# A layer-norm and gating pass run inside the last steps of an edge pass

## What was changed

The first pass of `route` moves into `edges`. `pipeline` takes a function `beside` that runs at the end of each step of an engine's program. From step 220 on, VectorE takes one batch of four node tiles a step (residual, statistics, moments), scales it at the end of the step after, and ScalarE and TensorE norm, transpose and gate it at the end of the step after that. The odd tiles' residual is added by GpSimd. The residual rows come through the score buffer `L` (four batches of four tiles) instead of a tensor of their own, and go from there to the output. The transposes use one bank of the score PSUM tensor `p_row`, the gate scores the other. The stores of the normed rows and of the output move ahead of the loads of the experts' weights. The choice of experts is made for all 49 tiles at once instead of in three parts.

```diff
-PARTS = ((0, 3 * BY), (3 * BY, 6 * BY), (6 * BY, 7 * BY))
+PARTS = ((0, NODE_TILES),)
...
+def pipeline(eng, steps, stages, un=UN, beside=None):
+        if beside is not None and i == 0:
+            beside(c)
...
+FT = 4
+FBATCHES = -(-NODE_TILES // FT)
+LAST_SUM = SUM - 1
+DIVISORS = {219: (0, 24), 223: (24, 32), 225: (32, 36), 227: (36, 40), 229: (40, 44), 231: (44, 48), 232: (48, NODE_TILES)}
+TAKEN = {b: 220 + b if b < 11 else 221 + b for b in range(FBATCHES)}
+
+
+def final_tiles(step):
+
+    return 2 * (step - LAST_SUM + 1) - (EB - 1)
...
+        x_words = L[:, :, :, :, :].rearrange("p a n h c -> p (a n h c)")
+        xT_words = locals_[:, :, :].rearrange("p a e -> p (a e)").bitcast(F32)
+        inv = apart[:, 0:NODE_TILES * H].rearrange("p (t h) -> p t h", h=H)
+        root_of, over_root = apart[:, NODE_TILES * H:NODE_TILES * (H + 1)], apart[:, NODE_TILES * (H + 1):NODE_TILES * (H + 2)]
+        mv = x_words[:, 4 * FT * D:4 * FT * D + 2 * NODE_TILES].rearrange("p (t n) -> p t n", n=2)
+        stats = x_words[:, 4 * FT * D + 2 * NODE_TILES:4 * FT * D + 2 * NODE_TILES + 6 * FT].rearrange("p (t n) -> p t n", n=6)
...
+                for n, (a, z) in enumerate(DIVISORS.values()):
+                    pool.wait_ge(inverted, n + 1)
+                    for t in range(a, z):
+                        own = acc[:, t, :, 0:C]
+                        nc.gpsimd.tensor_tensor(own, own, inv[:, t, :].unsqueeze(2).to_broadcast([P, H, C]), ALU.mult
+                                                ).then_inc(divided, 1)
+                        if t % 2:
+                            pool.wait_ge(back[t // FT % 4], 16 * (t // FT // 4 + 1))
+                            pool.wait_ge(divided, t + 1)
+                            to = x_row(t).rearrange("p (h c) -> p h c", c=C)
+                            nc.gpsimd.tensor_tensor(to, to, own, ALU.add).then_inc(odd_added, 1)
...
+                sp.wait_ge(scored, LIVE)
+                for b in range(4):
+                    load_kept(b)
+                for b in range(FBATCHES):
+                    store_residual(b)
+                    if b >= 1:
+                        store_normed(b - 1)
+                    if b >= 1 and b + 3 < FBATCHES:
+                        sp.wait_ge(residual_kept[(b - 1) % 4], 16 * ((b - 1) // 4 + 1))
+                        load_kept(b + 3)
+                store_normed(FBATCHES - 1)
+                for at in (NOWHERE, NOWHERE + P):
+                    sp.dma_start(d["out"][at:at + P, :], x_row(NODE_TILES - 1)).then_inc(residual_kept[0], 16)
+                for i in range(4):
+                    sp.wait_ge(residual_kept[i], 16 * (len(range(i, FBATCHES, 4)) + 2 * (i == 0)))
...
+                def invert(c):
+                    a, z = DIVISORS[c]
+                    assert z <= final_tiles(c)
+                    v.wait_ge(summed, 2 * LIVE)
+                    v.wait_ge(added, 2 * (c - LAST_SUM) + 2)
+                    own = inv[:, a:z, :]
+                    step(nc.vector.tensor_scalar(own, acc[:, a:z, :, C:C + 1].rearrange("p t h a -> p t (h a)"), 1e-16, None, ALU.add))
+                    nc.vector.reciprocal(own, own).then_inc(inverted, 1)
+
+                def take_batch(b):
+                    v.wait_ge(back[b % 4], 16 * (b // 4 + 1))
+                    for t in batch(b):
+                        if t % 2 == 0:
+                            v.wait_ge(divided, t + 1)
+                            to = x_row(t).rearrange("p (h c) -> p h c", c=C)
+                            nc.vector.tensor_tensor(to, to, acc[:, t, :, 0:C], ALU.add).then_inc(even_added, 1)
+                        else:
+                            v.wait_ge(even_added, evens(t))
+                            step(nc.vector.bn_stats(stats[:, (t - 1) % FT, :], x_row(t - 1)))
+                            v.wait_ge(odd_added, odds(t + 1))
+                            last = nc.vector.bn_stats(stats[:, t % FT, :], x_row(t))
+                    if batch(b)[-1] % 2 == 0:
+                        v.wait_ge(even_added, evens(batch(b)[-1] + 1))
+                        last = nc.vector.bn_stats(stats[:, batch(b)[-1] % FT, :], x_row(batch(b)[-1]))
+                    step(last)
+                    for t in batch(b):
+                        last = nc.vector.bn_aggr(mv[:, t, :], stats[:, t % FT, :])
+                    step(last)
+                    nc.vector.tensor_scalar(mv[:, tiles_of(b), 1], mv[:, tiles_of(b), 1], EPS, None, ALU.add).then_inc(sqrt_ready, 1)
+
+                def scale_batch(b):
+                    v.wait_ge(sqrt_done, b + 1)
+                    step(nc.vector.reciprocal(over_root[:, tiles_of(b)], root_of[:, tiles_of(b)]))
+                    nc.vector.scalar_tensor_tensor(mv[:, tiles_of(b), 0], mv[:, tiles_of(b), 0], -1.0, over_root[:, tiles_of(b)],
+                                                   ALU.mult, ALU.mult).then_inc(n_scaled, 1)
+
+                def take_nodes(c):
+                    if c in DIVISORS:
+                        invert(c)
+                    for b in range(FBATCHES):
+                        if TAKEN[b] == c:
+                            take_batch(b)
+                    for b in range(FBATCHES):
+                        if TAKEN[b] + 1 == c:
+                            scale_batch(b)
...
+                                     (1 - SUM, live(add(1)))], GROUPS, beside=take_nodes)
+                v.wait_ge(gate_in, 32)
+                v.wait_ge(gated, NODE_TILES)
+                nc.vector.tensor_tensor(acc[:, 0:NODE_TILES, :, :].rearrange("p t h c -> p t (h c)")[:, :, D:DL],
+                                        p_row[:, 1, 0:NODE_TILES * EXPERTS].rearrange("p (t e) -> p t e", e=EXPERTS),
+                                        bgb[:, :].unsqueeze(1).to_broadcast([P, NODE_TILES, EXPERTS]), ALU.add)
...
+                def root(b):
+                    act.wait_ge(sqrt_ready, b + 1)
+                    nc.scalar.activation(root_of[:, tiles_of(b)], mv[:, tiles_of(b), 1], ACT.Sqrt).then_inc(sqrt_done, 1)
+
+                def norm(t):
+                    act.wait_ge(n_scaled, t // FT + 1)
+                    nc.scalar.activation(acc_words(t)[:, 0:D], x_row(t), ACT.Identity, bias=mv[:, t, 0:1],
+                                         scale=over_root[:, t:t + 1]).then_inc(normed, 1)
+
+                def copy_turned(t):
+                    act.wait_ge(n_turned, t + 1)
+                    wait(act, gated, t - 3)
+                    nc.scalar.activation(xT_row(t), p_row[:, 0, 0:D], ACT.Copy).then_inc(turned_copied, 1)
+
+                def norm_nodes(c):
+                    for b in range(FBATCHES):
+                        if TAKEN[b] + 1 == c:
+                            root(b)
+                    for b in range(FBATCHES):
+                        if TAKEN[b] + 2 == c:
+                            for t in batch(b):
+                                norm(t)
+                                if t > batch(b)[0]:
+                                    copy_turned(t - 1)
+                            copy_turned(batch(b)[-1])
...
+                def turn_row(t):
+                    pe.wait_ge(normed, t + 1)
+                    wait(pe, turned_copied, t)
+                    for h in range(KD):
+                        last = nc.tensor.transpose(p_row[:, 0, h * P:(h + 1) * P],
+                                                   acc_words(t)[:, h * P:(h + 1) * P], s["ident"][:, :])
+                    last.then_inc(n_turned, 1)
+
+                def gate(t):
+                    pe.wait_ge(turned_copied, t + 1)
+                    for h in range(KD):
+                        last = nc.tensor.matmul(p_row[:, 1, t * EXPERTS:(t + 1) * EXPERTS], xT_row(t)[:, h * P:(h + 1) * P], wg[:, h, :],
+                                                start=(h == 0), stop=(h == KD - 1))
+                    last.then_inc(gated, 1)
+
+                def gate_nodes(c):
+                    for b in range(FBATCHES):
+                        if TAKEN[b] + 2 == c:
+                            if b == 0:
+                                pe.wait_ge(gate_in, 32)
+                                pe.wait_ge(rectified, 2 * LIVE)
+                            for t in batch(b):
+                                turn_row(t)
+                                if t > batch(b)[0]:
+                                    gate(t - 1)
+                            gate(batch(b)[-1])
...
-                for t in range(RT):
-                    if t % BY == 0:
-                        pool.wait_ge(inverted, t // BY + 1)
-                    nc.gpsimd.tensor_tensor(sums(t), sums(t), inv[:, t, :].unsqueeze(2).to_broadcast([P, H, C]), ALU.mult
-                                            ).then_inc(divided, 1)
...
-                    v.wait_ge(gated, z)
-                    step(nc.vector.tensor_tensor(g1[:, at, :], scores(a, z).rearrange("p (t e) -> p t e", e=EXPERTS), bgb[:, :].unsqueeze(1).to_broadcast([P, z - a, EXPERTS]),
```

(126 more changed lines are left out.)

24 lines of the change are left out of this document (7 added, 17 removed).

## The computation

```python
def gat(x, edge_index, edge_attr, W_l, b_l, W_r, b_r, att, bias):   # N=6250, D=256, H=8, C=32
    x_l = (x @ W_l + b_l).reshape(n, H, C); x_r = (x @ W_r + b_r).reshape(n, H, C)
    src, dst = edge_index
    g = leaky_relu(x_r[dst] + x_l[src], 0.2)
    alpha = einsum('ehc,hc->eh', g, att) + log(edge_attr)[:, None]
    ex = exp(alpha - segment_max(alpha, dst)[dst])
    denom = segment_sum(ex, dst)
    out = segment_sum(x_l[src] * (ex / (denom[dst] + 1e-16))[..., None], dst)
    return out.reshape(n, H * C) + bias

def ffn(x, Wg, bg, W1, b1, W2, b2):                                 # 8 experts, top 2, hidden 512
    scores = x @ Wg + bg
    mask = one_hot(top_k(scores, 2)).sum(-2)
    h = gelu(einsum('td,edh->teh', x, W1) + b1)
    y = einsum('teh,ehd->ted', h, W2) + b2
    return einsum('ted,te->td', y, mask)

x = x + gat(layernorm(x), (src, dst), edge_weight, ...)
x = x + ffn(layernorm(x), ...)
```

## Baseline

| what | value |
|---|---|
| measured time, median of 3 | 1861.45 us (1860.49 to 1862.51) |
| profiled execution | 1861.59 us, span 1859.6 us |
| busy share of the span | PE 91%, PEld 78%, DVE 77%, ACT 67%, POOL 69% |
| last scoring of a group (L849) begins | 1283.37 us |
| last sum into `acc` (L954) begins | 1322.90 us |
| first instruction of `route` begins | 1323.67 us |
| granted TensorE clock, 1300 to 1320 / 1320 to 1340 / 1340 to 1400 us | 1.00 / 0.64 / 0.50 |
| PE busy in the same stretches | 14.17 of 20 / 2.75 of 20 / 56.76 of 60 us |

### Profiler output for the unedited kernel

One profiled execution on the slowest core, in us unless ns is written; L12 is line 12 of the kernel. 1 busy time (PEld: TensorE's weight loads), 2 busy tenths in 40 slices (PEclk: granted clock), 3 DMA queues, 4 the chain that ended last, 5 costly groups with the idle time before them and its releaser, 6 DMA issues. The chain is left out here.

```text
span 1859.6 us, 36215 instructions
## 1 busy us (share of the span) xinstructions
PE 1701.3 (91%) x9397; PEld 1450.1 (78%) x9398; DVE 1438.6 (77%) x2718; ACT 1248.3 (67%) x3160; POOL 1284.7 (69%) x1335
## 2 busy tenths in 40 slices
PE   5785789999999999999999999998497799999998
PEld 3674578888878888888878788786396799999998
DVE  7684589999999999999999999998778433333343
ACT  3353489999999999999999999998470133232322
POOL 4776777777777777777777777772335576766775
PEclk9898899999999999999999999999757899999999
DMA  6788688887788888788888887882584244444444
GB/s 229 170 265 259 209 243 240 244 243 238 238 240 244 238 242 245 236 239 239 243 239 240 239 246 233 240 238 86 168 272 164 69 75 68 73 68 73 68 73 51
DMA packets 214750, 359.16 MB, mean 193 GB/s; under 512 B 44061, under 2 KB 103879, under 8 KB 214456
## 3 DMA queue, kind: packets, MB, share of 16 engines
q1 hardware_dynamic: 150392, 208.33, 34.8%
q0 software_dynamic: 63072, 147.92, 33.4%
q10 hardware_dynamic: 1120, 1.05, 0.2%
HBM read 302.77 MB, written 54.40 MB: 192 GB/s over the span
## 5 line engine op out<-in xcount | busy, mean ns | idle before, releaser
L769 POOL DMA_INDIRECT rows<-left_rows,idx x880 | 841.7, 956 | 269.2 <-issue 264.2
L1099 PE MATMUL p_row<-rights,hotT 128*128 128x256 f32 x1760 | 504.4, 368 | 55.6 <-DMA rows<-left_rows,idx 38.3
L1101 PE MATMUL p_row<-rows,ident 128*128 128x256 f32 x1760 | 529.0, 382 | 0.0
L1162 PE MATMUL p_gain<-W,hots 128*128 128x264 f32 x1760 | 471.5, 392 | 9.4 <-DVE acc L954 7.9
L1099 PEld LDWEIGHTS p_row<-rights,hotT 128*128 128x128 f32 x1760 | 322.3, 192 | 130.6 <-issue 82.3
L1162 PEld LDWEIGHTS p_gain<-W,hots 128*128 128x128 f32 x1760 | 324.5, 190 | 80.1 <-issue 17.7
L989 ACT ACTIVATE L<-p_row 128x512 f32<-128x512 f32 x440 | 259.3, 589 | 124.9 <-PE p_row L1101 123.3
L925 DVE TENSOR_TENSOR W<-rows,p_weights 128x1024 f32<-128x1024 f32 x220 | 267.1, 1214 | 49.0 <-PE p_gain L1162 46.6
L1616 ACT ACTIVATE e_hT<-e_ph,b_column 128x128 f32<-128x128 f32 x420 | 119.7, 368 | 267.5 <-PE e_ph L1641 267.5
L1059 ACT ACTIVATE far<-iota_row,dl 128x128 f32<-128x128 f32 x880 | 299.2, 391 | 0.0
L834 DVE TENSOR_TENSOR L<-L,p_weights 128x1024 f32<-128x1024 f32 x220 | 266.4, 1211 | 27.0 <-ACT L L989 27.0
(11 more groups left out here) (241 smaller groups left out, 1886.4 us busy)
## 6 DMA issues: line engine op xcount, KB each, us to landing
rights<-right_rows SPq DMA_DIRECT2D x440, 256.0 KB
locals<-item_locals SPq DMA_DIRECT2D x110, 256.0 KB, 3.8
rows<-left_rows,idx POOLq DMA_INDIRECT x880
right_rows<-p_parts SPq DMA_DIRECT2D x49, 256.0 KB
w<-in_L_ffn_W SPq DMA_DIRECT2D x16, 512.0 KB, 6.1
left_rows<-p_y SPq DMA_DIRECT2D x49, 132.0 KB
kept_rows<-X SPq DMA_DIRECT2D x7, 896.0 KB, 4.6
X<-kept_rows SPq DMA_DIRECT2D x7, 896.0 KB, 10.1
```

What stands on the lines that cost most here:

```text
L769: nc.gpsimd.indirect_dma_start(out=rows[:, g.slot(RINGS), n, :], out_offset=None, in_=d["left"][:, :], in_offset=bass.IndirectOffsetOnAxis ...
L1099: nc.tensor.matmul(to, hotT[:, g.slot(2), i, :], rights[:, g.slot(2), n, part * D:(part + 1) * D], start=(part == 0), stop=False)
L1101: last = nc.tensor.matmul(to, s["ident"][:, :], rows[:, g.slot(RINGS), i, 0:D], start=False, stop=True)
L1162: last = nc.tensor.matmul(p_gain[:, n, 0:D + H], hots[:, g.slot(2), i, :], W[:, g.slot(2), i, :, :].rearrange("p h c -> p (h c)"), start=( ...
```

## Measured

New time over old: 1.0493, so slower.

The changed kernel takes 1952.96 us (median of 8 runs, 1950.99 to 1956.7), the kernel before 1861.13 us (1859.45 to 1863.22): a ratio of 1.0493, with a 95% interval of 1.0481 to 1.0504. It is slower by 92 us. In the profiled executions the spans are 1952.3 and 1859.6 us, 92.7 us apart, and the placement of the nodes begins at 1507.09 instead of 1413.90 us, 93.2 us later. So the whole difference arises ahead of the placement, whose own tiles follow one another every 0.69 us as before.

The account below looks back on a forecast made before the run. A ring of waits between engines binds: eleven steps 151 us, lighter steps 16, tails 10 take the last gate from 1286 to 1463; choice 18 delays placement 78 us. With part of a clock loss, 1950 us, 8 in 10 between 1898 and 2000.

Parts of the forecast that it names:

- the ring: End of edge pass: VectorE's scales, ScalarE's norms, TensorE's turns, gates and next products run in a circle without overlap, 13.7 us against 2.9.
- The length of a turn: Edge pass steps: products and sums 3.8 us, VectorE's batch 4.8, norms, copies, handoffs and last gate about 5, together 13.7 us.
- The steps ahead of them: Edge pass, ahead of the eleven full steps: two lighter steps, 16 us.
- the tail behind them: Behind the eleven full steps: two tails, 10 us, bringing the last gate to about 1463 us.
- eight products: End of the edge pass before: TensorE makes eight products in 2.05 us in a step.
- The clock: TensorE busy for 40% of a turn may lose its clock, some 4 us a turn more, counted in part.
- The first pass is bound by VectorE: First pass before: bound by VectorE, an add of 0.49 and statistics of 0.41 us for each of 49 tiles.
- The start of the placement before: Kernel before: placement begins 40 tiles of 0.96 us, some 39 us, before 1442, at about 1403 us.
- The single choice: Between last gate and placement: one choice over all tiles instead of three, the count and the sums add some 18 us.
- the 78 us of delay: Start of the placement: near 1481 us in the changed kernel, 78 us later than before.
- The 11 us or so added for the clock: Edge pass steps: the counted part of some 4 us a turn for TensorE's lower clock.
- The way to the other side: Edge pass steps: norms and gates run under VectorE's sums, 7 us a step, 1852 us; faster by over 0.2% had 0.08.

## Review

### Why the prediction was right, and where its steps missed

The forecast was 1950 us, slower with a chance of 0.90, in a range of 1898 to 2000 us. The kernel took 1952.96 us, 1.0493 times the time before (1.0481 to 1.0504). That the number came out 3 us off is in part luck, as misses of 23 and 11 us offset each other (below).

**The main cause was named and is shown.** A step of the loop at the end of the edge pass took 15.7 us with a batch of the pass in it, where it had taken 2.9 us without. The forecast was that the order of the programs ties every step into a ring: VectorE's scales, ScalarE's norms, TensorE's turns and gates, and only behind them, in TensorE's program, the products that VectorE's next add waits for. In the changed kernel's trace VectorE waits 98.3 us for those products between 1300 and 1480 us. With the turns and gates put behind the next products, and nothing else changed, that wait was 36.9 us and the kernel took 1892.25 us. With the pass put behind the last step, in its new form, the kernel took 1876.58 us. So running the pass inside the steps costs 76.4 of the 92 us. Twelve extra products behind the gates of each batch cost 35.4 us, and the same twelve ahead of its transposes left the time where it was (1952.44 us).

**The length of a turn was set too short.** The forecast had 13.7 us. The trace has 15.7 us on average between VectorE's first adds of the steps (1313.09 to 1469.91 us, ten turns). By terms: from the scales to the next add 8.7 us in most turns, where the forecast had 6.1 (about 5 for norms, copies and the last gate, 1.1 to the first add); adding, scaling and adding 3.2, with a longer wait for the second product, where 2.7 were left; VectorE's batch 3.7, where 4.8 were forecast. The last shows that sums of mean durations overcount: two statistics and an add overlap at their edges, and the moments of four tiles took 0.38 us together. The first shows the half clock: a pair of transposes 0.66 us, the gates of a tile 0.86, a step's first two products 2.11 for four records, where four took 1.05 to 1.16 at full clock in the kernel before:

```profile
1305.40 1.16 PE L1162 MATMUL p_gain<-W,hots 128*128 128x264 f32 x4 [1.14 <-DVE acc L954]
```

Eleven turns, from 1298.21 to 1469.91 us, took 171.7 us instead of 151. The steps ahead of them took 4 us less than forecast and the tail behind them 6 more, so that the last gate ended at 1485.7 us instead of 1463. The forecast also called the work of TensorE in a step eight products; it is four, in eight records, which changed nothing in the sum.

**The clock was priced at some 4 us a turn, of which about 1 was counted, and it cost about 3.** The granted clock was 0.59 in most stretches of the ring, as feared. The Trainium skill, "TensorE: Matmul & The Clock Gate", section "What's actually happening", says that the gate is set by how busy TensorE has been recently; the trace agrees between these stretches, with 11.74 busy us of 20 at a clock of 0.59, against 19.28 of 20 at 1.00 before the ring. It does not agree by the profile's busy share alone: in the first pass of the kernel before, TensorE was busy for 56.76 of 60 us at a clock of 0.50. So the forecast's comparison, that TensorE busy for 40% might lose its clock "as it did in the first pass", was of unlike cases; what in the work keeps the clock low there, no run tests. With 24 extra products ahead of the transposes the handoffs ran at full clock and the step's products mostly did not: a turn took 14.4 instead of 15.7 us, 1.2 less by the unrounded numbers. The kernel took 1944.14 us, 8.8 us less, as in the last batch the extra products had no wait to fill and took 7.2 us on the path. With twelve extra products right in front of the step's products these ran at full clock, and a turn grew by only 2.9 us for 4.7 us of extra work, so that is another 1.8 us. Together the low clock costs about 3 us a turn, an estimate from these two runs; no run had both parts at full clock.

**"The first pass is bound by VectorE" was wrong.** The kernel before shows, late in its first pass, one tile every 1.17 us, and the row that keeps that pace is TensorE's, at half clock: turns at 1389.11, 1390.28 and 1391.45 us, while VectorE is done with its sums and waits 4.2 us for gates. Its timeline:

```profile
1389.11 0.67 PE L1476 MATMUL r_pt<-ident,acc 128*128 128x128 f32 x2
1390.28 0.67 PE L1476 MATMUL r_pt<-ident,acc 128*128 128x128 f32 x2
1391.45 0.67 PE L1476 MATMUL r_pt<-ident,acc 128*128 128x128 f32 x2
1393.99 0.33 DVE L1361 TENSOR_TENSOR r_g<-r_pg,r_bg 128x168 f32<-128x168 f32 x1 [4.20 <-PE r_pg L1483]
```

The mistake was to read VectorE's rows and not TensorE's two, which are busy for 42.3 us (gates) and 32.3 us (transposes) in a pass of 79 us from the last add to the last gate. It changed nothing in the sum, since the pass's length was not built from it.

**The start of the placement before was put at 1403 us, and is 1413.9.** It was counted back from 1442 us with 40 tiles of 0.96 us, the sum of three durations. The tiles follow one another every 0.69 us (1414.40, 1415.08, 1415.77), as the durations of successive instructions overlap in the profile. The kernel before:

```profile
1413.90 0.58 DVE L1423 TENSOR_SCALAR r_xT<-iota_row,r_slot_tile,r_value 128x105 f32<-128x105 f32 x2
1414.40 0.33 DVE L1425 TENSOR_SCALAR r_hot_row<-iota_row,r_slot_row 128x128 f32<-128x128 f32 x1
1414.59 0.57 DVE L1423 TENSOR_SCALAR r_xT<-iota_row,r_slot_tile,r_value 128x105 f32<-128x105 f32 x2
1415.08 0.31 DVE L1425 TENSOR_SCALAR r_hot_row<-iota_row,r_slot_row 128x128 f32<-128x128 f32 x1
```

A pace is read from starts, not from durations.

**The single choice was forecast at 18 us from the last gate to the placement, and took 21.4** (1485.7 to 1507.09). Before, it took 12.4 (1401.5 to 1413.90), as two of the three parts were chosen while the last tiles were gated. That is 9.0 us, and the rest of what the form of the work costs is in the pass itself: with it behind the last step the last gate came some 6 us later, measured from the last add, than in the kernel before.

Some of these misses offset each other, and that is luck: the last gate was set 23 us too early and the placement before 11 us too early; with the 3 us of the choice, the 78 us of delay that were summed became 93.2. The 11 us or so added for the clock brought the forecast near the measured time.

**The way to the other side,** norms and gates running under VectorE's sums at 7 us a step and 1852 us in all, did not come about: the steps took 10.3 us even with TensorE's order mended, of which 3.4 us were still waits for products, in part because ScalarE's marks for the next products stood behind the batch's copies. And even so mended, at 1892.25 us, the pass inside the steps was 15.7 us slower than the same pass behind them, at 1876.58 us. The Trainium skill, "Perfetto Trace Analysis", section "Optimization Strategy", says that interleaving stretches with different bottlenecks may help. Here, in the order that the kernel has, it cost 76.4 us, and no run shows a gain from it.

### What to carry to other kernels

Before work is moved into the idle time of a pipelined loop, draw who waits for whom through every engine's program order, not only through the data: an instruction placed ahead of the loop's next product is on the loop's path, even if nobody needs its result. Put it behind the product that the other engine waits for; here that one move was worth 60.7 us. It did not make the move into the loop pay: the pass behind the loop was faster still. Where the steps are 2.9 us long and the added chain of small handoffs is some 9 us a batch, the chain sets the step. Spreading it over several steps on every engine may help; no run here tried it.

### What the runs showed of the hardware that was not expected

- The granted clock of a stretch does not tell at which clock its critical instructions ran: twelve extra products ahead of the transposes raised the granted clock of 1360 to 1380 us from 0.59 to 0.72, and in that turn, with 4.35 us of idling between, a pair of transposes still took 0.66 to 0.69 us and four records of the step's products 2.11. With 24 and 1.52 us of idling, the transposes behind them took 0.41 instead of 0.66 us.
- Useless work in front of a thin stretch on the path pays for a good part of itself: twelve products of 4.7 us a batch, right ahead of the step's products, brought these from 2.11 to 1.06 us for four records, and the kernel grew by 35.4 us where 61.6 us were added.
- The handoff of a tile between TensorE and ScalarE, through one bank, repeated every 1.22 us at half clock and every 0.97 at full. Doubling TensorE's clock shortened it by a fifth only, since at full clock ScalarE's norm of 0.59 and copy of 0.38 us set the pace.
